# A gated recurrence on TensorE: the input product as one native fp32 matmul instead of nine bf16 ones

**Profile.** The page is one execution under the profiler, slowest core; times in us unless marked ns, Lnnn a source line. Parts: engine busy times, 40 slices in busy tenths (PEclk is TensorE's granted clock), DMA queues, the critical chain, the costliest instruction groups (busy, mean ns, idle before and its releaser), DMA issues.

```text
span 2258.0 us, 162741 instructions
## 1 busy us (share of the span) xinstructions
PE 2064.0 (91%) x62504; PEld 1955.2 (87%) x62504; DVE 2058.4 (91%) x17923; ACT 1298.7 (58%) x8721; POOL 333.7 (15%) x785
## 2 busy tenths in 40 slices
PE   8999999999999999999999999999999999999987
PEld 8888888888888888888888888888888888888886
DVE  8999899999999999999999999999999999999988
ACT  5555555555555555555555555555555555555554
POOL 3111111111111111111111111111111111111110
PEclk9999999999999999999999999999999999999995
DMA  1000000000000000000000000000000000000000
GB/s 55 23 23 14 23 17 20 23 14 23 23 14 23 14 23 23 13 23 23 14 23 14 23 23 14 23 21 16 23 14 23 23 14 23 18 18 23 14 18 13
DMA packets 20724, 45.68 MB, mean 20 GB/s; under 512 B 2608, under 2 KB 2608, under 8 KB 20016
## 3 DMA queue, kind: packets, MB, share of 16 engines
q1 hardware_dynamic: 19584, 35.66, 4.7%
q10 hardware_dynamic: 432, 0.02, 0.0%
HBM read 18.89 MB, written 16.78 MB: 16 GB/s over the span
## 4 chain that ended last, share of the span: by engine, by line
DVE 46%; PE 39%; ACT 8%; issue 7%; DMA 0%; POOLq 0%; DVEq 0%
PE set_bank L339 38%; DVE aux_bank L534 20%; DVE aux_bank L524 15%; ACT aux_bank L409 8%; DVE aux_s L534 4%; DVE hist L471 4%; DVE hist L477 4%; PE in_bank L293 1%; PE set_bank L302 0%; DMA wz_whole<-wz_dram 0%; DVE wz_rest L454 0%; DVE wh_rest L454 0%; DVE zpart L500 0%; DVE wz_part L459 0%; DVE xpart L466 0%
## 5 line engine op out<-in xcount | busy, mean ns | idle before, releaser
L339 PE MATMUL set_bank<-hist,wh_part 128*128 128x24 bf16 x49152 | 1405.4, 173 | 173.4 <-DVE hist L477 163.7
L339 PEld LDWEIGHTS set_bank<-hist,wh_part 128*128 128x128 bf16 x49152 | 1306.6, 96 | 270.2 <-DVE hist L477 262.4
L409 ACT ACTIVATE aux_bank<-aux_bank 128x8 f32<-128x8 f32 x3072 | 497.8, 162 | 894.4 <-DVE aux_bank L524 894.3
L524 DVE TENSOR_REDUCE aux_bank<-set_bank 128x8 f32<-128x24 f32 x3072 | 588.7, 192 | 180.6 <-PE set_bank L339 147.9
L293 PE MATMUL in_bank<-xpart,wz_part 128*128 128x128 bf16 x9072 | 677.0, 218 | 0.0
L477 DVE TENSOR_TENSOR hist<-hist 128x8 f32<-128x8 f32 x4092 | 616.0, 162 | 0.0
L534 DVE TENSOR_TENSOR_SCAN aux_bank<-aux_bank,zu 128x16 f32<-128x16 f32 x3072 | 594.8, 194 | 1.7
L471 DVE TENSOR_TENSOR hist<-hist 128x8 f32<-128x8 f32 x4092 | 575.6, 161 | 0.0
L415 ACT ACTIVATE hist<-aux_bank 128x8 f32<-128x8 f32 x3072 | 539.3, 176 | 51.8
L293 PEld LDWEIGHTS in_bank<-xpart,wz_part 128*128 128x128 bf16 x9072 | 522.6, 96 | 0.0
L248 POOL TENSOR_TENSOR zpart<-zpart 128x128 f32<-128x128 f32 x504 | 201.8, 400 | 883.7 <-DVE zu L481 878.7
(11 more groups left out here) (31 smaller groups left out, 67.1 us busy)
## 6 DMA issues: line engine op xcount, KB each, us to landing
xpart<-x_dram SPq DMA_DIRECT2D x64, 256.0 KB, 2.7
y_dram<-ybuf SPq DMA_DIRECT2D x64, 256.0 KB, 2.2
wz_whole<-wz_dram SPq DMA_DIRECT2D x4, 256.0 KB, 4.7
wh_whole<-wh_dram SPq DMA_DIRECT2D x4, 256.0 KB, 5.9
alpha_s<-alpha_dram ACTq DMA_DIRECT2D x1, 2.0 KB, 4.0
hist<-h_dram ACTq DMA_DIRECT2D x1, 16.0 KB, 4.4
bias_s<-bias_dram ACTq DMA_DIRECT2D x1, 2.0 KB, 4.7
```

The lines of the kernel that those rows point to most:

```text
L339: mm = pe.matmul(part_sets(j), w_block("h", w, j, k), upper(hist[:, before, :, cols(k)]), start=False, stop=(i == FINAL[j]), skip_group_ch ...
L409: nc.scalar.activation(gate_pairs(j)[:, 1::2], aux[j][:, SUM_AT:SUM_AT + B], ACT.Sigmoid)\
L524: dve.tensor_reduce(aux[j][:, SUM_AT:SUM_AT + B], part_sets(j).rearrange("p a c -> p c a"), AX.X, ALU.add).then_inc(pre_sum[j], 1)
```

**Starting point.**

| what | value |
|---|---|
| median of three runs | 2257.53 us (2256.87 to 2259.84) |
| span of the profiled execution | 2258.0 us |
| mean granted clock of TensorE over the span | 0.98 |
| granted clock, 2205 to 2210 us | 1.00 |
| granted clock, 2210 to 2215 us (the last input product is issued at 2209.23) | 0.73 |
| TensorE busy with matmuls | 2064.0 us (91%) |
| of that, input product (L293), 9072 matmuls | 677.0 us, 218 ns each |
| of that, recurrent matmuls (L339), 49152 | 1405.4 us, 173 ns each |
| VectorE busy | 2058.4 us (91%) |
| of that, splits of x (L466), 500 | 144.8 us, 290 ns each |
| ScalarE busy | 1298.7 us (58%) |
| chain that ended last | VectorE 46%, TensorE 39%, ScalarE 8%, issue 7% |
| first recurrent matmul | 21.05 us after the start |

**Reference program.**

```python
x = x + scan(h0, x, W, b, alpha)        # x: 8 x 1024 x 512 fp32, W: 512 x 1024

def step(h, z_t):                       # 1024 steps, each waits for the one before
    gate = sigmoid(h @ Wh.T + z_t @ Wz.T + b)
    h_new = tanh(h * (1.0 - alpha) + gate * z_t)
    return (h_new, h_new)
```

**Change tried.** The input product of a pair of chunks is one matmul of the fp32 weights and the fp32 x as they were loaded. The bf16 parts of Wz and x, their splits on VectorE, and the copies of Wz's parts on ScalarE are gone; the buffers and semaphores go with them. The order of TensorE's work in a step is as it was. Before the loop, VectorE takes input chunk j and then Wh's chunk j in turn.

```diff
-                for w in range(PARTS):
-                    for a in range(PARTS):
-                        mm = pe.matmul(bank[:, 0:BLK * B], w_block("z", w, j, k),
-                                       upper(xpart[:, parity, a, :, cols(k)]),
-                                       start=(k == w == a == 0), stop=(k == CH - 1 and w == a == PARTS - 1))
-                mm.then_inc(in_mm, 1)
+                pe.matmul(bank[:, 0:BLK * B], w_whole["z"][:, j, k * P:(k + 1) * P], xbuf[:, parity, :, cols(k)],
+                          start=(k == 0), stop=(k == CH - 1)).then_inc(in_mm, 1)
...
-                                pe.wait_ge(x_split, now + CH + 2 * BLK)
+                                pe.wait_ge(loaded_x[parity], dmas + 32)
...
-            split_w("z", 0)
-            split_block_x(0)
-            for j in range(1, CH):
-                split_w("z", j)
-            split_w("h", 0)
-            split_w("h", 1)
-            split_input(0)
-            split_w("h", 2)
-            split_block_x(1)
-            split_input(1)
-            split_w("h", 3)
-            split_input(2)
-            split_input(3)
+            for j in chunks:
+                split_input(j)
+                split_w(j)
...
-                    q, r = divmod(s, PIECE)
-                    if has_block(last, parity, 2) and q in (1, 2):
-                        if q == 1 and r == 0:
-
-                            dve.wait_ge(loaded_x[parity], dmas + 32)
-                        if q == 2:
-
-                            dve.wait_ge(x_rest, now - s + 2 * BLK + 4 * (r + 1))
-                        split_x(parity, [r], q)
```

More of the change, by code:

```diff
@@ L81, in cond_resid_kernel @@
         w_whole = {m: sb(f"w{m}_whole", [P, CH, CH * P], fp32) for m in "zh"}
-        w_rest = {m: sb(f"w{m}_rest", [P, CH, CH * P], fp32) for m in "zh"}
-        w_part = {m: sb(f"w{m}_part", [P, PARTS, CH, CH * P], bf16) for m in "zh"}
+        w_rest = sb("w_rest", [P, CH, CH * P], fp32)
+        w_part = sb("w_part", [P, PARTS, CH, CH * P], bf16)
         bias_s = sb("bias_s", [P, CH], fp32)
@@ L87, in cond_resid_kernel @@
         ident = sb("ident", [P, P], bf16)
-        xpart = sb("xpart", [P, 2, PARTS, BLK, COLS], fp32)
+        xbuf = sb("xbuf", [P, 2, BLK, COLS], fp32)
         zu = sb("zu", [P, BODY, COLS, 2], fp32)
@@ L109, in cond_resid_kernel @@
         w_part01 = sem("w_part01")
-        w_part2 = {m: sem(f"w{m}_part2") for m in "zh"}
+        w_part2 = sem("w_part2")
         leak_link = sem("leak_link")
         aux_clear = sem("aux_clear")
-        x_rest = sem("x_rest")
-        x_split = sem("x_split")
         in_mm = sem("in_mm")
@@ L145, in arg_pairs, with w_block @@
             return aux[j][:, ARG_AT:ARG_AT + 2 * B]
-        def w_block(m, w, j, k):
-            return w_part[m][:, w, j, k * P:(k + 1) * P]
+        def w_block(w, j, k):
+            return w_part[:, w, j, k * P:(k + 1) * P]
         def x_steps(at):
@@ L176, in load_x @@
             def load_x(t, parity):
-                sp.dma_start(xpart[:, parity, 0], x[:, x_steps(t)].rearrange("p (t c) -> p t c", c=COLS))\
+                sp.dma_start(xbuf[:, parity], x[:, x_steps(t)].rearrange("p (t c) -> p t c", c=COLS))\
                     .then_inc(loaded_x[parity], 16)
@@ L239, in _ @@
             for j in chunks:
-                pool.wait_ge(w_rests, CH + j + 1)
-                pool.tensor_tensor(w_part["h"][:, 2, j], w_rest["h"][:, j], upper(w_rest["h"][:, j]), ALU.subtract)\
-                    .then_inc(w_part2["h"], 1)
+                pool.wait_ge(w_rests, j + 1)
+                pool.tensor_tensor(w_part[:, 2, j], w_rest[:, j], upper(w_rest[:, j]), ALU.subtract)\
+                    .then_inc(w_part2, 1)
             def split_input(parity, j, a):
@@ L312, in _ @@
                 if parity == 0:
-                    pe.wait_ge(w_part01, j + 1)
-                    pe.wait_ge(w_part2["z"], j + 1)
+                    pe.wait_ge(loaded_w["z"][j], 16)
                 if j == 0:
-                    pe.wait_ge(x_split, BLK * (parity + 1))
+                    pe.wait_ge(loaded_x[parity], 16)
                 for k in chunks:
@@ L323, in _ @@
             open_step(0)
-            pe.wait_ge(w_part01, 2 * CH)
-            pe.wait_ge(w_part2["h"], CH)
+            pe.wait_ge(w_part01, CH)
+            pe.wait_ge(w_part2, CH)
             def emit(t, dmas, last):
@@ L338, in emit @@
                             pe.wait_ge(h_split[k], now + 1)
-                        mm = pe.matmul(part_sets(j), w_block("h", w, j, k), upper(hist[:, before, :, cols(k)]),
+                        mm = pe.matmul(part_sets(j), w_block(w, j, k), upper(hist[:, before, :, cols(k)]),
                                        start=False, stop=(i == FINAL[j]), skip_group_check=True)
@@ L381, in copy_z, with copy_w @@
                 nc.scalar.copy(zu[:, at:at + PIECE, :, 0],
[L382 to L395, removed]
+                               xbuf[:, parity, q * PIECE:(q + 1) * PIECE, :]).then_inc(z_copied, 4)
+            def copy_w(j):
+                act.wait_ge(loaded_w["h"][j], 16)
+                nc.scalar.copy(w_part[:, 0, j], upper(w_whole["h"][:, j]))
+                act.wait_ge(w_rests, j + 1)
+                nc.scalar.copy(w_part[:, 1, j], upper(w_rest[:, j])).then_inc(w_part01, 1)
             act.wait_ge(loaded_c, 48)
@@ L402, in _ @@
                 if n < CH:
-                    copy_w("h", n)
+                    if n == 0:
+                        act.wait_ge(loaded_x[0], 16)
                     copy_z(0, n)
+                    copy_w(n)
             def sigmoid(j, now):
@@ L448, in _, with split_w @@
         def _(dve):
[L449 to L454, removed]
+            def split_w(j):
+                dve.wait_ge(loaded_w["h"][j], 16)
+                dve.tensor_tensor(w_rest[:, j], w_whole["h"][:, j], upper(w_whole["h"][:, j]), ALU.subtract)\
                     .then_inc(w_rests, 1)
[L456 to L467, removed]
             def second_part(j, slot):
@@ L484, in _ @@
                 dve.memset(gate_pairs(j), 0.0).then_inc(aux_clear, 1)
[L486 to L492, removed]
             def split_input(j):
```

**Predicted.** It took the loop of VectorE's h split and TensorE's 48 recurrent matmuls as the bound; 2257.5 less 5 us of start plus 1,000 x 0.085 us of low clock gave 2338, predicted as 2335 us, range 2245 to 2395.

**Outcome.** The edit cost 7.0% of the run time.

The kernel after takes 2418.76 us (median of 4 runs, 2418.48 to 2419.87) where the kernel before takes 2258.69 us: a ratio of 1.0704, 95% interval 1.0686 to 1.0723. It is 160 us slower.

The account below looks back on a forecast made before the run.

Parts of the forecast that it names:

- the clock: TensorE in the loop: granted clock low (0.50) for most of the run, likeliest case; step 2.23 us, 0.085 us more.
- The input product is off the path: Recurrent step of 2.15 us: product runs after the 48 matmuls, in TensorE's wait; removed work buys nothing per step.
- The cost of the native product: Input product on TensorE: four passes, 4/9 of 0.53 us, about 0.24 us; anything up to 0.68 us fits the gap.
- The earlier start: Ahead of the loop: first recurrent matmul, at 21.05 behind wz and x splits, comes some 5 us earlier.
- the sum: Whole kernel: 2257.5 - 5 + 1,000 x 0.085 = 2338 us, from earlier start and low-clock steps.
- a product that might outlast its gap: Native product at the low clock: if it lasts longer than the idle time, the time goes up towards 2400.
- the case that the forecast described: Whole run: clock low for most of it, steps 0.085 us longer, start 5 us earlier; 2338 us, predicted as 2335.

**Why the prediction was half right: the clock was seen, the jump was not.**

**Main cause of the outcome.** The kernel went from 2258.7 to 2418.8 us for two reasons of about equal size. First, with one native matmul in place of nine bf16 ones per step, TensorE fell from a granted clock of 0.99 to 0.50, and a step of the recurrence went from 2.145 to 2.233 us: 90 us over 1,024 steps. Second, the change took 283 instructions out of TensorE's code ahead of the loop, and so moved the loop within the instruction stream. The loop jumps back to its start 30 times, once per 32 steps, and behind each jump TensorE stopped after nine matmuls for 2.3 to 2.9 us. With one more stop in the last body, written out behind the loop, that is 79 us in all, against 6 before. With 16 warm-up matmuls added ahead of the loop and nothing else, the kernel after took 2337.05 us, 82 us less: the second reason alone. With filler work put back beside the native product, and the loop's begin and end both at harmless places, it took 2255.03 us, 0.19% under the kernel before, so no third loss is left.

**The input product is off the path: right.** The prediction had VectorE's split of h and the 48 recurrent matmuls as the loop that sets the step, with the product in a gap. At the low clock the step is 2.233 us with the native product in it, 2.23 us with four bf16 passes and VectorE's splits of x, and 2.23 us near the end of the kernel before, where there is no product at all. So neither the product nor the splits of x are worth anything per step, other than through the clock.

**The cost of the native product: right.** In the kernel after, 16 native products ahead of the loop took 4.16 us at a clock of 1.00, 0.26 us each:

```profile
5.79 4.16 PE L289 MATMUL set_bank<-xbuf,wz_whole 128*128 128x128 f32 x32
```

In the kernel with filler, a product also holds the queue for 1233.09 - 1232.83 = 0.26 us in the loop. The page FP8 and Floating Point Precision of the Trainium skill (section "TensorE Precision Notes") gives true fp32 four passes through the array; the estimate from that was 0.24 us. The trace agrees. At the low clock it is 0.56 us and still fits.

**The clock: right.** It was read from the kernel before, where the clock fell to 0.50 once no input product was left and a step then took 2.23 us. The kernel after has 0.50 all through its loop and 2.233 us per step. The cause is how much work the step holds. The kernel before, with four of its nine bf16 passes and no fp32, went into its loop at 1.00, fell to 0.50 by 25 us, and took 2.23 us a step as well. With 640 columns of unread filler added to the native product the clock was 0.98, and that kernel went into its loop at the low clock (0.54 from 15 to 20 us) and was at 1.00 from 25 us on. So neither the format nor the quiet stretch ahead of the loop keeps the clock down. The stops don't either: with the loop moved they were gone and the clock was still 0.50.

**The earlier start: right in direction, mis-sized.** Five microseconds were forecast; the first recurrent matmul came at 18.47 instead of 21.05, 2.6 us. ScalarE and VectorE now take the input and Wh chunk by chunk, and TensorE waited its last 1.9 us there for GpSimd to finish a part of Wh.

**The step that failed: the sum held everything but the jump.** The prediction added the step's 0.085 us a thousand times and took off the start: 2338 us, about 2335. The range went to 2395 only for a product that might outlast its gap. It kept the time between bodies as it was. In fact that term grew by 73 us, and 2418.76 lies beyond the range because of it alone. It was there to be asked: in the kernel before, 21 us of start and 1,024 steps of 2.145 us make 2218 of 2258 us, and the diff shortens the code ahead of the loop. The run with the loop moved, 2337.05 us, is the case that the forecast described. That it came so close is partly luck: of its 77 us over the kernel before, the steps are 90 (85 were forecast), the start takes off 2 (5 were forecast), and the small delays between steps are some 10 us shorter than before, which nobody had forecast.

**How the jump costs.** The page Runtime: NRT & Kernel Launch of the Trainium skill (section "Instruction fetch mechanics") says that instructions are refilled in blocks of 256 and that a taken branch to a block that isn't held stops the engine until the block is fetched. The runs bear this out. A body that touches one block more or less moves 30 or 31 packets more or less through the instruction queue in a run (449 packets with 14 blocks, 479 to 481 with 15, 510 and 512 with 16, 542 with 17).

Two places cost time. (A place is counted from the start of its block.) If the body begins just before a block ends (238 and 241 instructions in), TensorE runs out after nine and after seven matmuls, and waits 2.3 to 3.2 us; bodies that begin 9 or 14 in don't. If the jump comes soon after a block began, TensorE waits at the jump: 2.1 to 2.8 us in all 30 jumps at 52 instructions in, 1.2 to 1.7 us in all 30 at 110, 1.3 to 1.75 us in 22 of them at 150, 1.3 to 1.4 us in 3 at 174 (the kernel before), and never at 212 or 244, where some 0.4 to 0.5 us are left, put down to VectorE. So the kernel before was itself at the edge: it lost 119 us with twelve warm-up matmuls fewer.

The traces have the packets of the instruction queue with their times, and these show the wait directly. In the stop at 1214.40 us of the kernel after, a packet began at 1214.44, 0.46 us behind the body's first matmul, and ended at 1215.37; TensorE went on at 1216.72. In all 60 stops of this kind in two kernels, TensorE went on 1.2 to 1.6 us after the end of such a packet. In all 85 waits at a jump in four kernels, the body's first matmul came 1.6 to 1.8 us after the end of a packet; where nothing waited at 212 or 244, the packet had ended 2.47 us or more before it. How long a wait is follows from when that packet begins.

That the blocks begin where the table puts them is inferred, from one fitted number, but the last body tests it: behind the loop, each of the seven kernels stops once more, six of them exactly where the next block should begin and one six instructions ahead of it. That was after 21 matmuls (42 instructions) where the loop ended at 212, after 5 where it ended at 244, and after 40 where it ended at 174.

**What to carry to other kernels.**

Before taking work off TensorE because it is off the critical path, look for a stretch of the trace where that work is already missing: its granted clock and its step are the forecast. When a diff changes the number of instructions in or ahead of a loop, compare the timeline at the jump and the waits for "issue" before judging the change itself: here 32 instructions ahead of the loop were worth 82 us. Judge two variants of a loop only with their begin and end at comparable places in the instruction stream.

**What the runs showed of the hardware that was not expected.**

- A busy share close to that of before did not mean the same clock. In the kernel after TensorE was busy for 466 of 500 us and had a clock of 0.50; before it was busy for 460 of 500 and had 0.99.
- Halving the clock costs the 48 recurrent matmuls little: 1.37 us became 1.46. So most of the spacing of these matmuls of 24 columns doesn't follow the granted clock. The native product doubled, 0.26 to 0.56 us.
- Twelve matmuls fewer in the warm-up made the bf16 kernel 119 us slower (2379.36 against 2260.4 us).
- In that kernel both stops fall into one pass: from 1268.04 to 1277.35, 9.31 us went by for two steps that otherwise take 4.29. The 5.0 us lost are more than two steps.
